# More adjacency batches inside the first attention, their compares from SBUF, and a feed-forward with a linear product

## The diff under test

The groups of the attention take two and three batches in place of one and two (`SIDE`), 90 in all by the code that makes the number even. Their compares read bf16 tiles in SBUF (`iota_reps_a`). The half batches of a group are split into the first four and the rest, and placed between the expansions and sums on TensorE; ScalarE evicts the rest after the first half's sums; VectorE makes the first batch of a group of three a group ahead. The joins are scattered after 20 of the 25 gathers of the final rows. In the feed-forward, with relu(h) and min(h, 0) = h - relu(h), the product with the negative half is replaced by one product of the tile with W1 (W2 prelu_w), which is computed once, and the difference of the two second weights is applied to the positive half; the bias is folded too.

```diff
-    SIDE = [0 if ... else 1 if g < NT + 2 else 2 for g in range(GROUPS)]
+    SIDE = [0 if ... else 2 if g < NT + 2 else 3 for g in range(GROUPS)]
...
+        iota_reps_a = (part.take([128, 2], BF16), part.take([HID, 2], BF16))
...
+        def units_in(g):
+            units = range(2 * SIDE_BEFORE[g], 2 * SIDE_BEFORE[g + 1])
+            return units[:4], units[4:]
...
# GpSimd, in the loop of the final rows' gathers
-            pool.wait_ge(neutral_written, 16 * 6)
-            pool.wait_ge(JV.sem, JV["rows"])
-            for c in range(SB):
...
+                if t == NT - 6:
+                    pool.wait_ge(neutral_written, 16 * 6)
+                    pool.wait_ge(JV.sem, JV["rows"])
+                    for c in range(SB):
...
# ScalarE
+            spread_labels(2)
             for g in range(GROUPS):
-                if g + 1 < GROUPS:
-                    spread_labels(2 * g + 2)
...
-                for i in range(2 * SIDE_BEFORE[g], 2 * SIDE_BEFORE[g + 1]):
+                for i in early_units:
                     counts_kept(i)
...
+                    if i == 0:
+                        for late in late_units:
+                            counts_kept(late)
+                        if g + 2 < GROUPS:
+                            spread_labels(2 * g + 4)
...
# TensorE, in a group
-                if more:
-                    expanded(g + 1, 1, tiles_at)
...
-                for i in range(2 * SIDE_BEFORE[g], 2 * SIDE_BEFORE[g + 1]):
+                for i in early_units[:1]:
+                    counts(i)
+                if more:
+                    expanded(g + 1, 1, tiles_at, (0, 1))
+                for i in early_units[1:2]:
+                    counts(i)
+                if more:
+                    expanded(g + 1, 1, tiles_at, (2, 3))
+                for i in early_units[2:]:
                     counts(i)
...
-                bank_read(g)
                 if 2 <= g < NT + 2:
+                    bank_read(g)
                     past_tiles(g - 2)
...
                 group_sums(g, 0)
                 if more:
                     expanded(g + 1, 2, tiles_at)
+                for i in late_units[:1]:
+                    counts(i)
+                if more:
                     expanded(g + 1, 3, tiles_at)
+                for i in late_units[1:]:
+                    counts(i)
                 group_sums(g, 1)
...
# TensorE, feed-forward
+            for c in range(FC):
+                nc.tensor.matmul(ps[3][:, 0:D], W1_turned[:, c, :], W2_below[:, c, :], start=(c == 0), stop=(c == FC - 1))
...
             def ffn_first(t, b):
-                wait(pe, S["hidden"], 2 * (t - 1))
+                wait(pe, S["read"], 2 * (t - 1))
                 for c in range(FC):
+                    if c == FC // 2:
+                        wait(pe, S["result"], t - 1)
+                        nc.tensor.matmul(product_in[b][1][:, 0:D], xT[b][:, :], W_linear, start=True, stop=False)
...
-                pe.wait_ge(S["hidden"], 2 * (t + 1))
-                for c in range(FC):
-                    mm = nc.tensor.matmul(product_in[b][1][:, 0:D], under[b][:, c * 128:(c + 1) * 128], W2_below[:, c, :], start=False, stop=(c == FC - 1))
...
# VectorE
-                if n < EARLY:
-                    lows, cols = (bc(row.unsqueeze(1).unsqueeze(3), [128, AK // 2, row.shape[1], 2]) for row in (node_col0, node_row[:, 0:HID]))
-                else:
-                    lows, cols = (bc(rep.unsqueeze(1), [128, AK // 2, rep.shape[1], 2]) for rep in (iota_lo_rep, iota_col_rep))
+                reps = iota_reps_a if n < EARLY else (iota_lo_rep, iota_col_rep)
+                lows, cols = (bc(rep.unsqueeze(1), [128, AK // 2, rep.shape[1], 2]) for rep in reps)
...
+                done_ahead = int(SIDE[g] > 2)
                 if SIDE[g]:
-                    onehots(SIDE_BEFORE[g])
+                    onehots(SIDE_BEFORE[g] + done_ahead)
                 products(g, 1)
                 maxima(g)
                 if SIDE[g] > 1:
-                    onehots(SIDE_BEFORE[g] + 1)
+                    onehots(SIDE_BEFORE[g] + done_ahead + 1)
                 hots(g)
                 weigh(g)
+                if g + 1 < GROUPS and SIDE[g + 1] > 2:
+                    onehots(SIDE_BEFORE[g + 1])
...
-                        last = v.tensor_scalar(under[b][:, c * 128:(c + 1) * 128], product_in[b][2 * side][:, k * 128:(k + 1) * 128], b1[:, c:c + 1], 0.0, ALU.add, ALU.min)
```

More of the change, by code:

```diff
@@ L135, in gnn_kernel @@
     PLANE_COLS = [(c, min(PLANE, ASTEPS - c)) for c in range(0, ASTEPS, PLANE)]
-    SIDE = [0 if g < PLANES_AT + PLANES + 1 or g in (LABELS_AT + 5, JOINS_AT + 3) or g >= GROUPS - 2 else 1 if g < NT + 2 else 2 for g in range(GROUPS)]
+    SIDE = [0 if g < PLANES_AT + PLANES + 1 or g in (LABELS_AT + 5, JOINS_AT + 3) or g >= GROUPS - 2 else 2 if g < NT + 2 else 3 for g in range(GROUPS)]
     SIDE_BEFORE = [sum(SIDE[:g]) for g in range(GROUPS + 1)]
@@ L246, in gnn_kernel @@
         staged_a = [part.take([NT, PCOLS], BF16), Zone(hT_both).take([NT, PCOLS], BF16)]
+        iota_reps_a = (part.take([128, 2], BF16), part.take([HID, 2], BF16))
+        assert part.at <= NT * D
         kv_out = [Zone(parts_out[0].rearrange("p s w -> p (s w)")).whole[:, k * 256:(k + 1) * 256] for k in range(4)]
@@ L321, in unit_of @@
             return n, half, hots_of[0][n % 2], hots_of[1][n % 2], staged[:, :, at:at + PAIR * PER_BANK], bank
-        above, under = (hT, hT2), tuple(x[:, :, :].rearrange("p c n -> p (c n)") for x in (hb, hn))
+        above = (hT, hT2)
+        W1_turned, W_linear = hn, hb[:, 0, :]
         biased = Zone(zone, rest_end).take([NT, D])
@@ L488, in gnn_kernel @@
         PV = Marks(sem("prep_made"), ("ident", 1), ("steps past", 1), ("cont", 1), ("al sums", 1), ("planes_read", 2), ("labels", 1), ("cont read", 1),
[L489 to L492, removed]
+                   ("end rows", 1), ("ends", 1), ("starts read", 1), ("end labels read", 4), ("join lines", 1), ("join to", 1), ("W2 parted", 1))
+        JT = Marks(sem("join_turned"), ("ends", 1), ("spread", 2), ("end rows", 1), ("turned", 1), ("W1 turned", 1), ("folded", 1))
+        JV = Marks(sem("join_made"), ("ends read", 1), ("diffs", 1), ("totals", 1), ("rows", 1), ("b2", 1))
+        JA = Marks(sem("join_copied"), ("exps", 1), ("copied", 2), ("W1", 1), ("folded", 1))
         TS = {n: Signals(n, sem) for n in ("proj", "ffn", "typed", "gcn")}
@@ L724, in _ @@
                                              in_offset=bass.IndirectOffsetOnAxis(ap=last_part_i[:, t:t + 1], axis=0)).then_inc(JS[f"final_landed{int(t in halves[1])}"], 16)
-            pool.wait_ge(neutral_written, 16 * 6)
-            pool.wait_ge(JV.sem, JV["rows"])
-            for c in range(SB):
-                nc.gpsimd.indirect_dma_start(out=joins_d, out_offset=bass.IndirectOffsetOnAxis(ap=join_to_i[:, c:c + 1], axis=0),
-                                             in_=join_rows[:, c, :], in_offset=None).then_inc(JS["scattered"], 16)
+                if t == NT - 6:
+                    pool.wait_ge(neutral_written, 16 * 6)
+                    pool.wait_ge(JV.sem, JV["rows"])
+                    for c in range(SB):
+                        nc.gpsimd.indirect_dma_start(out=joins_d, out_offset=bass.IndirectOffsetOnAxis(ap=join_to_i[:, c:c + 1], axis=0),
+                                                     in_=join_rows[:, c, :], in_offset=None).then_inc(JS["scattered"], 16)
             def sums_of(k):
@@ L864, in _ @@
             spread_labels(1)
+            spread_labels(2)
             for g in range(GROUPS):
-                if g + 1 < GROUPS:
-                    spread_labels(2 * g + 2)
+                early_units, late_units = units_in(g)
                 act.wait_ge(FS["below"], g + 1)
@@ L898, in _ @@
                 nc.scalar.copy(lift[:, cols], ps[2 * k + 1][:, 0:THALF]).then_inc(JA.sem, 1)
+            act.wait_ge(JT.sem, JT["W1 turned"])
+            nc.scalar.copy(view(W1_turned[:, :, :], "p c i -> p (c i)"), ps[3][:, :]).then_inc(JA.sem, 1)
+            act.wait_ge(JT.sem, JT["folded"])
+            nc.scalar.copy(W_linear, ps[3][:, 0:D]).then_inc(JA.sem, 1)
             def sqrt_degree(k):
@@ L1100, in _, with expanded @@
             pe.wait_ge(PS["labels_copied"], 2)
-            def expanded(g, q, tiles_at):
+            def expanded(g, q, tiles_at, steps=range(4)):
                 h = 2 * g + q // 2
@@ L1108, in expanded @@
                     pe.wait_ge(FS["product"], n - 1)
-                for j in range(4):
+                for j in steps:
                     at = (q % 2) * 4 + j
@@ L1112, in expanded @@
                                           Q[:, bass.ds(tiles_at[4 * q + j], 128)], start=True, stop=True)
-                mm.then_inc(FS["expanded"], 1)
+                if j == 3:
+                    mm.then_inc(FS["expanded"], 1)
             def words_of(g):
@@ L1302, in _ @@
             pe.wait_ge(weights_loaded, 16 * len(weight_loads))
```

(33 more changed lines are left out.)

## What the kernel has to compute

```python
x = _layernorm(x + L0(x))   # 8-head edge attention, layernorm, feed-forward, layernorm
x = _layernorm(x + L1(x))   # sum over edge_index, scaled by deg^-1/2 at both ends
x = _layernorm(x + L2(x))   # typed 4-head attention over the edges, residual, relu
x = _layernorm(x + L3(x))   # the same scaled sum, then a linear layer

# the feed-forward of L0
h = rst @ W1 + b1
h = jnp.where(h >= 0, h, prelu_w * h)
ffn = h @ W2 + b2

# the sums of L1 and L3 (dis from the degrees)
norm = dis[src] * dis[dst]
out = segment_sum(h[src] * norm[:, None], dst, num_segments=N)
```

## Baseline

| | |
|---|---|
| median of three runs | 3079.99 us (3079.0 to 3083.4) |
| the profiled execution | 3088.16 us, its span 3086.4 us |
| busy over the span | TensorE 61%, VectorE 68%, ScalarE 45%, GpSimd 54% |
| 77 to 640 us, attention, first part | TensorE 404.15, VectorE 401.19, ScalarE 223.05, GpSimd 383.41 us busy of 563 |
| 640 to 1235 us, attention, the rest | TensorE 403.46, VectorE 485.60, ScalarE 254.61, GpSimd 418.38 us busy of 595 |
| 1310 to 1415 us, feed-forward | TensorE 74.07, VectorE 81.01, ScalarE 35.68, GpSimd 0.00 us busy of 105 |
| 1415 to 1590 us, late batches | TensorE 94.36, VectorE 165.83, ScalarE 92.63, GpSimd 0.00 us busy of 175 |

### Its profile

One profiled execution on the slowest core, in us unless ns is written; L12 is line 12 of the kernel. 1 busy time (PEld: TensorE's weight loads), 2 busy tenths in 40 slices (PEclk: granted clock), 3 DMA queues, 4 the chain that ended last, 5 costly groups with the idle time before them and its releaser, 6 DMA issues. The chain is left out here.

```text
span 3086.4 us, 43816 instructions
## 1 busy us (share of the span) xinstructions
PE 1893.5 (61%) x13118; PEld 1556.0 (50%) x13118; DVE 2088.9 (68%) x4792; ACT 1381.1 (45%) x3306; POOL 1675.3 (54%) x1762
## 2 busy tenths in 40 slices
PE   1677777776756676184559774555555555551795
PEld 0466666665655665183434354555555555550343
DVE  2376688888878797478970177777777777776304
ACT  1333344444434443044520056777777777771102
POOL 0476577777766775400002247777777777774121
PEclk6788888877777777596989986777777777775897
DMA  3655466666655665201345323444444444442551
GB/s 89 208 175 160 148 198 210 195 200 209 199 183 176 195 204 177 54 1 54 129 161 218 132 55 104 117 117 120 126 118 117 117 117 117 119 126 59 213 200 55
DMA packets 198183, 437.61 MB, mean 142 GB/s; under 512 B 52730, under 2 KB 98952, under 8 KB 197912
## 3 DMA queue, kind: packets, MB, share of 16 engines
q1 hardware_dynamic: 118274, 260.92, 23.1%
q0 software_dynamic: 68992, 168.64, 21.1%
q10 hardware_dynamic: 10774, 6.13, 0.8%
HBM read 272.91 MB, written 162.63 MB: 141 GB/s over the span
## 5 line engine op out<-in xcount | busy, mean ns | idle before, releaser
L711 POOL DMA_INDIRECT zone<-kv_d,T_ends x830 | 791.6, 954 | 402.8 <-issue 246.9
L749 POOL DMA_INDIRECT zone<-h_d,zone x744 | 706.3, 949 | 226.8 <-issue 222.2
L1386 PE MATMUL ps<-zone 128*128 128x132 f32 x3150 | 507.0, 337 | 442.3 <-ACT zone L979 442.3
L1386 PEld LDWEIGHTS ps<-zone 128*128 128x128 f32 x3150 | 494.9, 248 | 454.4 <-ACT zone L979 450.0
L952 ACT ACTIVATE zone<-zone,minus_node 128x128 f32<-128x128 f32 x1600 | 475.8, 388 | 0.0
L1111 PE MATMUL ps<-R,zone 128*128 x1664 | 340.6, 373 | 120.8 <-ACT zone L844 67.0
L1111 PEld LDWEIGHTS ps<-R,zone 128*128 128x128 f32 x1664 | 307.4, 266 | 142.2 <-issue 133.1
L1363 PE MATMUL ps<-zone 128*128 128x512 bf16 (+1 forms) x1500 | 307.8, 367 | 90.0 <-DVE zone L2022 90.0
L736 POOL DMA_INDIRECT sums_d<-hb,sum_to_i x40 | 38.9, 972 | 507.4 <-ACT hb L937 498.3
L1200 PE MATMUL ps<-zone 128*128 128x136 f32 x1664 | 279.3, 325 | 20.3 <-ACT X L859 5.8
L1200 PEld LDWEIGHTS ps<-zone 128*128 128x128 f32 x1664 | 251.4, 226 | 37.5 <-ACT zone L888 11.2
(11 more groups left out here) (475 smaller groups left out, 2850.4 us busy)
## 6 DMA issues: line engine op xcount, KB each, us to landing
zone<-adj_d SPq DMA_DIRECT2D x18, 3200.0 KB, 10.9
parts_d<-zone SPq DMA_DIRECT2D x104, 544.0 KB, 3.3
state_att<-zone SPq DMA_DIRECT2D x62, 884.0 KB, 3.9
zone<-labels_d SPq DMA_DIRECT2D x52, 512.0 KB, 6.3
adj_d<-zone SPq DMA_DIRECT2D x46, 400.0 KB, 2.4
zone<-kv_d,T_ends POOLq DMA_INDIRECT x830
zone<-h_d,zone POOLq DMA_INDIRECT x744
adj_d<-X SPq DMA_DIRECT2D x14, 400.0 KB, 4.5
```

Of the source, the lines that this page charges most:

```text
L711: nc.gpsimd.indirect_dma_start(out=ring_slots[:, h % RING, at, :], out_offset=None, in_=kv_d, in_offset=bass.IndirectOffsetOnAxis(ap=edge_ ...
L749: nc.gpsimd.indirect_dma_start(out=gathered[b][:, j * w:(j + 1) * w], out_offset=None, in_=table, in_offset=bass.IndirectOffsetOnAxis(ap=i ...
L1386: mm = nc.tensor.matmul(chosen_in[b], chosen_by[b][:, t, :], H_rows[:, t, 0:D + H2], start=(t == 0), stop=(t == NT - 1))
```

## A guess before measuring

GpSimd's gathers were taken as the attention's nearest limit. Late batches 61, feed-forward 20 and joins 3, less 5 of attention delay, gave 79 us less: 3,001 us, 8 in 10 between 2,975 and 3,035.

## On the chip

The kernel now needs 0.55% less time.

The kernel after the change takes 3063.97 us (five runs, 3058.04 to 3066.71) against 3079.19 us; the ratio is 0.9945, 95% interval 0.9931 to 0.9960. It is about 17 us or 0.55% faster, clear of the noise and small.

The account below looks back on a forecast made before the run.

Parts of the forecast that it names:

- the late batches: Stage after the attention: 34 of 92 late batches move into the attention, each about 1.8 us of compares, saving about 61 us.
- the feed-forward: Four negative-half products, 26.8 us of TensorE, give way to 50 linear-product instructions of about 0.135 us, 6.7 us: 20 us less.
- the joins: End of the attention: scattering the joins before the last five gathers saves at most five times 1.25 us, counted as 3.
- the cost of 34 more batches in the attention: Attention: added VectorE, TensorE and ScalarE work mostly does not show with GpSimd as floor; some 5 us of delay.
- The step on the floor: First attention: no engine full, GpSimd's 830 gathers with issue are the nearest limit, about 1,040 us of roughly 1,130.
- The step that dismissed the hold: Second attention: gathers take 0.949 us beside 62 multiplications of 1.877 us with both operands in SBUF, so holding is unlikely.
- the hold of all 160 us of compares: Rival, attention: compares with two SBUF operands hold GpSimd's gathers off for all 90 x 1.8 us, giving 3,160 us; 3 in 100.

## Afterwards

### Why the prediction was wrong

It forecast 3,001 us, between 2,975 and 3,035, that is 79 us less, and the kernel took 3,064 us. What was to be taken off the path came off, if not in full: the late batches, the feed-forward and the joins were to give 84 us and gave about 73. The step that failed is the cost of 34 more batches in the attention. It was put at 5 us, with no working but that GpSimd's gathers are the floor; the attention's last gather starts 44 us later, though group 13 began 27 us sooner, for a reason that the prediction didn't have. From group 13 on the attention thus lost 71 us.

**The main cause: two costs inside the attention, each shown by undoing it alone.** VectorE made the third batch of a group of three between the maxima and the weighing, where it had to wait for TensorE to count the group's first batch (3.14 us in one such group). With the third batch made behind the weighing, and nothing else changed, the kernel took 3017.5 us, 49 us less by the ratios, and GpSimd's waits for TensorE's sums fell from 70.8 to 11.8 us. The move also took the batch's own 1.8 us of compares out of the weighing's way, and TensorE's granted clock in those groups was 0.82 in place of 0.76; that the place costs 49 us is shown, how they divide among these is not. The other cost is the compare's operands: with both in SBUF, GpSimd's gathers that begin during a pair of compares end only 0.33 us after it, or 0.82 us where they begin during its second one, and the 830 gathers cost 822.4 us in place of 791.6. With one operand in PSUM, still in bf16 and still 1.218 us, a gather took 952 ns again and the kernel 3045.81 us, 22 us less. With both undone it took 2995.7 us; the sum of the two is 71 us, as much as the attention had lost from group 13 on by the two traces. That this comes near the forecast of 3,001 us is in part luck, since the unforeseen lead of the first groups is in it.

**The step on the floor was right, and used wrongly.** The prediction named GpSimd's gathers as the nearest limit of the attention and then let VectorE's and TensorE's new work hide behind it. It hides only while it leaves the gathers alone and keeps every group's sums in time; each cost broke one of these. The floor had no slack to hide anything in: gathers, their issue and the waits for TensorE's sums were 791.6 + 246.9 + 53.2 us before, the whole 1,092 us from first gather to last, where the prediction set 1,040 against roughly 1,130. The prediction counted the half batches' work on TensorE and ScalarE, about 1 us each, and not the order: which instruction waits for which, and what stands behind the one that waits. The kernel and the diff show it: two one-hot tiles, three batches in a group, and the third ahead of the weighing.

**The step that dismissed the hold rested on a misread row.** It said that gathers of 0.949 us run beside multiplications of 1.877 us with both operands in SBUF. That row reads `zone<-zone,ps`: one operand comes from PSUM. 62 gathers begin during these multiplications, at 0.946 us each, which shows that one PSUM operand holds nothing back. It was no evidence about two SBUF operands. The rival, the hold of all 160 us of compares, was also too large: a pair costs only gathers that begin during it, 34.6 us in all. In the old kernel, compares from SBUF and nothing else made it 9 us slower while they took 82 us off VectorE (the wide ones alone fell from 127.7 to 68.3 us).

The Trainium skill's "GPSIMD Engine Reference", section Key points, names contention with VectorE's instructions that have two SBUF inputs. The trace agrees, with the 77 gathers that ended only after the compares. The Trainium skill's "SBUF — State Buffer", section SBUF: two separate sides, calls the shared pair of ports a lock that the one who starts first keeps. A gather that had begun was indeed not held (55 of them, at most 0.95 us), but the compares that began while one ran showed no delay in turn (1.222 us, against 1.230 us for the other 35).

**The late batches: right mechanism, nearly the right size.** 34 batches at 1.8 us, 61 us, were to leave VectorE's stretch behind the feed-forward; it got 55.1 us shorter (155.0 to 99.9 us).

**The feed-forward: 20 us forecast, 12 us measured.** The four products with the negative half gave way to one linear product a tile. It took 12.3 us and not 6.7: its 50 instructions cost 0.246 us each, where the forecast took 0.135 from the busy time of 200 overlapping matmuls divided by their count. The products with W1, between whose halves it now stands, rose from 28.3 to 32.5 us:

```profile
L1307 PE MATMUL ps<-xT,W 128*128 128x128 f32 x200 | 28.3, 287 | 0.2 <-ACT xT L798 0.2
```

With those of the positive half (27.2 to 26.6 us) TensorE's products fell by 10.9 us in all, and the stretch from 77.4 to 65.3 us.

**The joins: 3 us forecast for scattering them earlier, 5.7 us measured** between the end of the last sums and the first normalised tile. No run put the old place back alone, so that the scatter did it is not shown.

**An unforeseen gain that hardly counts.** On ScalarE the change also spreads the next group's labels earlier, and groups 4 to 12 of the attention fell from 23.3 to 20.1 us each. With the spreading put back alone they took 23.2 us, but the kernel 3068.83 us, 0.9948 of the one before where the change has 0.9945: most or all of the lead is lost again in later groups, among which groups 32 to 37 are quicker with the old place (22.9 against 24.6 us). How much of it remains is open.

### What to carry to other kernels

Where GpSimd's gathers set the pace, look at the operands of every VectorE instruction beside them: a PSUM operand in bf16 gave the same speed without holding a gather. When more work is put into a loop that overlaps engines, follow each new instruction's wait and ask what stands behind it in its engine's program; moving one batch of a group two lines down was worth 49 us, more than the 17 us that the whole change had gained. And read a row's operand names to the end before resting a step on them.

### What the runs showed of the hardware

- In the trace of the kernel after, where VectorE makes two compares back to back, each with two SBUF operands, a gather that begins during the first ends 0.33 to 0.34 us after the second, in all 64 cases; none ended between the two. One that begins during the second ends 0.81 to 0.82 us after it, in all 13 cases. One that began before the pair isn't delayed (55 cases, at most 0.95 us).
- A compare of 128x2048 in bf16 takes 1.218 us with one operand read as bf16 from PSUM and 1.225 us with both in SBUF, against 2.281 us where the PSUM operand is f32. "VectorE: DVE Perf Modes" in the Trainium skill, section Why PSUM operands drop a tier, allows a PSUM operand the doubled rate in 16 bits. The run agrees.
